# Gate products of a matrix-memory attention: sixteen gate columns streamed past held tokens instead of token columns past four strips of weights

## The chip, the cores and the metric

The kernel runs on one core of a Trainium2 chip. The metric is the device time in microseconds of one execution, as a median over runs. One core has TensorE (matrix products), VectorE, ScalarE, GpSimd and SyncE, which run their own queues of instructions and wait for each other by semaphores. A matrix product of TensorE is written as two operations: a load of the operand that is held in the array (up to 128 columns), and a matmul, in which the other operand's columns are streamed past it.

## The reference

Two layers of attention and feed-forward work on 16 sequences of 128 tokens with 256 features. The change touches only the gates of the first layer's attention:

```python
def _L0_xattn_ref(q, k, v, igate_kernel, igate_bias, fgate_kernel, fgate_bias):
    x = jnp.concatenate([q, k, v], axis=-1)        # q = layernorm(x), k = v = ctx_1024
    ig = x @ igate_kernel + igate_bias             # 768 x 8 each
    fg = x @ fgate_kernel + fgate_bias
    ...
    log_fg = jax.nn.log_sigmoid(fg)
    cs = cumsum(log_fg)
    log_D = (cs - cs.T)[1:, 1:] masked + ig.T
    D = exp(log_D - max_log_D)
    C = (q @ k.T / sqrt(32)) * D
    return C / (max(|sum C|, exp(-max_log_D)) + EPS) @ v
x = x + _L0_xattn_ref(_layernorm(x), ctx_1024, ctx_1024, ...)
x = x + _L0_ffn_ref(_layernorm(x), ...)            # 8 experts, top 2, capacity 320
x = x + _L1_xattn_ref(_layernorm(x), ctx_1024, ...)
x = x + _L1_ffn_ref(_layernorm(x), ...)            # three blocks, quantised weights and LoRA
```

## The kernel before

The whole computation is one program. Each engine has its own list of instructions, written out by hand in the order in which it runs them, and each instruction carries the semaphores it waits for. Nothing reorders them but the hand-written order.

The stage that the change touches is the first. A tile is one sequence, 128 tokens of 256 features; there are NB = 16 of them, in NG = 4 groups of G = 4. SyncE's queue issues the loads: the first two sequences of `x`, then for each group the rest of `x` (into `xres`) and after it the group's context, already transposed (into `ctxT`); then the context by tokens (`ctx_tok`), small constants and weights. VectorE takes the statistics of a group (`stats1`, L888 to L893), GpSimd makes the reciprocal root (L451), VectorE normalises a tile into `xn`, a ring of four inside `scratch` (`norm1`, L879). TensorE transposes the tile's two halves (`turn_x`, L1516), ScalarE copies the result out of PSUM into `xnT` (`copy_xT`, L573). VectorE does the statistics of group g+1 ahead of the normalising of group g.

The gates of a group (`gates`, L1540) are four products side by side. Each holds 32 columns of gate weights, of which 16 are real and 16 are zero (`gk_raw` and `gk_ctx`, zeroed by GpSimd at L423), and streams the group's 512 tokens past them. Two of the products are for the halves of `xnT`, two for those of `ctxT`; each writes a strip of 32 partitions of one PSUM bank. ScalarE copies the bank into `gates_sb` and adds the bias (`copy_gates`, L582). TensorE then turns this back, and sums the four strips, with one product for each tile whose held operand is 128 tokens of `gates_sb` and whose streamed operand is the 16 columns of `gate_sum` (`turn_gates`, L1549). VectorE copies the result for all 16 tiles at once (L921). In TensorE's order `gates` of a group stands two tiles after the group's last tile, and `turn_gates` two tiles later still.

A short serial part follows, on one tile of 128 by 128 gate values: two more transposes, the logarithm of the sigmoid, two scans along the tokens, a maximum, and the operands `neg_hi` and `neg_lo`. Then comes the attention's main loop over 32 half sequences (L1576 to L1606 on TensorE), which needs all of it.

A float32 product is shown by the trace as two records, each with its own load; a transpose is shown as one.

Of the kernel before, what the change touches and what calls it, by code (L numbers as in the profile page):

```python
# [12 lines left out]
P = 128  # L13
ALU = mybir.AluOpType
ACT = mybir.ActivationFunctionType
AX = mybir.AxisListType
# [12 lines left out]

def mega_kernel(nc, x, ctx, ctx_T, igate_kernel, igate_bias, fgate_kernel, fgate_bias, gate_w, gate_b,  # L30
                w1, w2, Wq, Wv, qweights_T, scales_T, biases, lora_a, lora_b_T, columns, out):
    NB, S, D = x.shape
    NH = igate_kernel.shape[1]
    HD = D // NH
    E, _, FF = w1.shape
# [4 lines left out]
    DC, FC = D // P, FF // P  # L40
    CAP = int(CAP_FACTOR * T / E)
    SLOTS = E * CAP
    G = 4
    NG = NB // G
    GT = G * P
# [7 lines left out]
    with ExitStack() as stack:  # L53
        def sb(name, shape, dt=F32):
            return stack.enter_context(nc.sbuf_tensor(name, shape, dt))
# [7 lines left out]
        def place(name, first, shape, dt=F32):  # L63
            return nc.alloc_sbuf_tensor_at(name, shape, dt, offset=first)

        def sem(name):
            return stack.enter_context(nc.semaphore(name))
# [16 lines left out]
        features, weights, raw, mixed = region("features", 48), region("weights", 32), region("raw", 16), region("mixed", 16)  # L84
        scale_sb = place("scale_sb", raw, [P, NL, DC, D])
        xnT = place("xnT", features, [P, DC, T])
        ctxT = place("ctxT", features + 32 * KB, [P, DC, T])
# [6 lines left out]
        wT_lo = sb("wT_lo", [P, NL, DC, D], F32R)  # L94

        STRIP = P // (2 * DC)
        gk_raw = sb("gk_raw", [P, 3 * DC, STRIP])
        gk_ctx = sb("gk_ctx", [P, DC, STRIP])
        gate_bias = sb("gate_bias", [P, 1])
        gate_sum = sb("gate_sum", [P, 2 * NH])  # L100
        router_w = sb("router_w", [P, DC, E])
# [9 lines left out]
        B2 = BV + DC  # L111
        NROWS = B2 + E * DC
        cols = sb("cols", [P, NROWS])


        ident = sb("ident", [P, P])
# [22 lines left out]
        rstd2 = sb("rstd2", [P, 2])  # L139
        gates_sb = place("gates_sb", mixed, [P, 2, GT])  # L140
        gates_tok = sb("gates_tok", [P, 2 * NH, NB])
# [106 lines left out]
        bank = [stack.enter_context(nc.psum_tensor(f"bank{i}", [P, 512], F32)) for i in range(8)]  # L248
# [4 lines left out]
        ctxT_in = [sem(f"ctxT_in{g}") for g in range(NG)]  # L253
# [17 lines left out]
        x_turned, x_copied = sem("x_turned"), sem("x_copied")  # L271
        gkctx_ready, gates_done, gates_copied = sem("gkctx_ready"), sem("gates_done"), sem("gates_copied")
        gates_tok_done, gates_tok_copied, gates_turned, split_ready = (
# [7 lines left out]
        qblk_ready, vaug_ready = [sem("qblk_even"), sem("qblk_odd")], sem("vaug_ready")  # L281
        gk_zeroed = sem("gk_zeroed")
        maxb_done, qk_done, exp_done, qblk_zeroed, c_ready, cv_done, heads_copied = (
# [34 lines left out]
        def _(sp):  # L318
# [4 lines left out]
            for g in range(NG):  # L323
                t = 2 if g == 0 else g * G
                sp.dma_start(xres[:, t:(g + 1) * G, :], xv[:, t:(g + 1) * G, :]).then_inc(x_in[g], 16)
                sp.dma_start(ctxT[:, :, g * GT:(g + 1) * GT], ctx_T[:, :, g * GT:(g + 1) * GT]).then_inc(ctxT_in[g], 16)
            for g in range(NG):
                sp.dma_start(ctx_tok[:, g * G:(g + 1) * G, :], cv[:, g * G:(g + 1) * G, :]).then_inc(ctx_in[g], 16)
            sp.dma_start(cols[:, :], columns).then_inc(cols_in, 16)
            sp.dma_start(la_sb[:, :, :], lora_a.rearrange("l r d -> r l d")).then_inc(ffnw_in, 16)  # L330
# [76 lines left out]
            for k in range(2):  # L407
                t = NB - G + k * G // 2
# [6 lines left out]
        def _(pool):  # L415
# [6 lines left out]

            pool.memset(gk_raw[:, :, :], 0.0).then_inc(gk_zeroed, 1)  # L423
            pool.memset(gate_bias[:, :], 0.0).then_inc(gk_zeroed, 1)
            pool.memset(ident[:, :], 0.0).then_inc(pool_step, 1)
# [137 lines left out]
        def _(act):  # L563
            act.wait_ge(gk_zeroed, 2)
            act.dma_start(gk_raw[:, :, 0:NH], igate_kernel.rearrange("(c p) h -> p c h", p=P)).then_inc(gk_in, 16)
            act.dma_start(gk_raw[:, :, NH:2 * NH], fgate_kernel.rearrange("(c p) h -> p c h", p=P)).then_inc(gk_in, 16)
            act.dma_start(gate_bias[0:NH, :], igate_bias.unsqueeze(1)).then_inc(gk_in, 16)
            act.dma_start(gate_bias[NH:2 * NH, :], fgate_bias.unsqueeze(1)).then_inc(gk_in, 16)


# [4 lines left out]

            def copy_gates(g):
                act.wait_ge(gates_done, g + 1)
                if g == 0:
                    act.wait_ge(gk_in, 64)
                elif g >= 2:  # L580
                    act.wait_ge(gates_tok_done, G * (g - 1))
                nc.scalar.activation(gates_sb[:, g % 2, :], bank[4 + g % 2][:, :],  # L582
                                     ACT.Identity, bias=gate_bias[:, 0:1]).then_inc(gates_copied, 1)

            for t in range(NB):
                copy_xT(t)
                if t % G == 2 and t >= G:
                    copy_gates(t // G - 1)
            copy_gates(NG - 1)

# [183 lines left out]
            for i in range(NB + TO_NORM):  # L774

                if TO_SCORE <= i < NB + TO_SCORE:
                    b = i - TO_SCORE
                    act.wait_ge(smax_ready, b + 1)
                    if b >= 2:
                        act.wait_ge(attn_turned, b - 1)  # L780
                    nc.scalar.activation(attn[:, b % 2, :], bank[b % 2][:, 0:P], ACT.Exp,
                                         bias=smax[:, 0, b % 2:b % 2 + 1],
# [73 lines left out]
        def _(dve):  # L856
            steps = [0]
            vec = nc.vector

            def step(ins):  # L860
                steps[0] += 1
                ins.then_inc(dve_step, 1)
# [19 lines left out]
            def stats1(g):  # L882
# [7 lines left out]
                for t in range(g * G, (g + 1) * G):  # L890
# [14 lines left out]
            link(vec.tensor_scalar(head_sel[:, :], head_sel_p[:, :], -1.0, None, ALU.mult))  # L905
            vec.tensor_reduce(gate_sum[:, :], ident[:, :].rearrange("p (k r) -> p r k", r=STRIP)[:, 0:2 * NH, :],
                              AX.X, ALU.add).then_inc(gkctx_ready, 1)
            for g in range(NG):
                if g + 1 < NG:
                    stats1(g + 1)  # L910
                for t in range(g * G, (g + 1) * G):
                    norm1(t)
                if g == 0:
                    dve.wait_ge(gk_in, 64)
                    vec.tensor_tensor(gk_ctx[:, :, :], gk_raw[:, DC:2 * DC, :], gk_raw[:, 2 * DC:3 * DC, :],
                                      ALU.add).then_inc(gkctx_ready, 1)
# [38 lines left out]
            gmax, fabs, lf, fl, fsum, key_gate, fm, lim = (gsc[:, k, :] for k in (1, 2, 0, 4, 5, 6, 7, 0))  # L955
            step(vec.tensor_copy(lf, fg))
            settle()
# [7 lines left out]
            settle()  # L965
            vec.tensor_tensor(key_gate, ig, fsum, ALU.subtract).then_inc(gsum_ready, 1)
            dve.wait_ge(gsum_ready, 1)
# [544 lines left out]
        def _(pe):  # L1512
# [15 lines left out]

            def gates(g):

                pe.wait_ge(x_copied, G * (g + 1))
                pe.wait_ge(ctxT_in[g], 16)
                if g == 0:
                    pe.wait_ge(gkctx_ready, 2)
                if g >= 2:
                    pe.wait_ge(gates_copied, g - 1)
                at = slice(g * GT, (g + 1) * GT)
                for k in range(2 * DC):
                    kernel, acts = (gk_raw, xnT) if k < DC else (gk_ctx, ctxT)
                    ins = mm(bank[4 + g % 2][k * STRIP:(k + 1) * STRIP, :], kernel[:, k % DC, :], acts[:, k % DC, at],  # L1540
                             start=True, stop=True)
                ins.then_inc(gates_done, 1)

            def turn_gates(g):

                pe.wait_ge(gates_copied, g + 1)
                for t in range(G):
                    at = (g * G + t) * 2 * NH
                    mm(bank[7][:, at:at + 2 * NH], gates_sb[:, g % 2, t * P:(t + 1) * P], gate_sum[:, :],  # L1549
                       start=True, stop=True).then_inc(gates_tok_done, 1)  # L1550

            for t in range(NB):
                turn_x(t)
                if t >= G and t % G == 1:
                    gates(t // G - 1)
                if t >= G and t % G == 3:
                    turn_gates(t // G - 1)
            gates(NG - 1)
            turn_gates(NG - 1)
            pe.wait_ge(gates_tok_copied, 1)  # L1560
# [370 lines left out]

_INS = ["x", "ctx_1024", "ctx_T", "L0_xattn_igate_kernel", "L0_xattn_igate_bias", "L0_xattn_fgate_kernel",
        "L0_xattn_fgate_bias", "L0_ffn_gate_w", "L0_ffn_gate_b", "L0_ffn_w1", "L0_ffn_w2",
        "L1_xattn_Wq", "L1_xattn_Wv", "qweights_T", "scales_T", "L1_ffn_biases", "L1_ffn_lora_a", "lora_b_T",
# [28 lines left out]
```

## Time and profile before

| | |
|---|---|
| median of 3 runs | 471.97 us (469.51 to 472.54) |
| profiled execution | 470.87 us |
| span of its trace | 469.1 us |
| TensorE matmul, busy | 404.5 us (86%) |
| TensorE load, busy | 333.8 us (71%) |
| VectorE, busy | 355.5 us (76%) |
| ScalarE, busy | 279.7 us (60%) |
| GpSimd, busy | 182.5 us (39%) |

Times within the trace are in microseconds from the start of the span. PE is TensorE's matmuls, PEld its loads, DVE VectorE, ACT ScalarE, POOL GpSimd, SP SyncE; a q behind a name is the engine's queue. The granted clock of TensorE is a share of its full 2.4 GHz: 1.00 is 2.4 GHz, 0.50 is 1.2 GHz. The 1.7 us between span and time lie around the program and are the same for any edit inside it.

### The profile page before, as it was taken

The page shows a single profiled execution, that of the slowest core. Times are in us where ns is not written, and L with a number is a line of the kernel's source. Part 1 is how long each engine was busy: PE and PEld are TensorE (multiplying, and loading weights), DVE is VectorE, ACT ScalarE, POOL GpSimd, SP SyncE. Part 2 cuts the span into 40 slices and gives each one's busy share as a digit, 9 for nine tenths or more (in the row PEclk, how much of TensorE's full clock was granted, in tenths as well). Part 3 has the DMA queues.
Part 4 walks back from the last instruction along what each step waited for, and adds up shares of the span by engine and source line. Part 5 has one row for each costly group of instructions (what it writes and reads, how often), then busy time and mean ns, then how long its engine had stood idle before and what let it go on. Part 6 is the DMA issues. An engine that isn't in the chain of part 4 may idle for free.

```text
span 469.1 us, 8137 instructions
## 1 busy us (share of the span) xinstructions
PE 404.5 (86%) x2436; PEld 333.8 (71%) x2444; DVE 355.5 (76%) x1168; ACT 279.7 (60%) x687; POOL 182.5 (39%) x189
## 2 busy tenths in 40 slices
PE   0757999999977699999999999678888789989994
PEld 0434777777635399999999999356676678879773
DVE  5726799999977367678676776168998789989985
ACT  1348988888424257566656753235765378688670
POOL 4310234877877200000000000488885366566620
PEclk9996999999975699999999999979999989999998
DMA  8997022111100424554646430222100000000014
GB/s 247 322 330 235 18 97 86 45 49 50 38 20 28 140 69 146 175 179 138 218 123 206 143 119 29 73 77 57 33 17 2 0 3 0 1 0 0 1 39 141
DMA packets 34135, 43.32 MB, mean 92 GB/s; under 512 B 4802, under 2 KB 28990, under 8 KB 34096
## 3 DMA queue, kind: packets, MB, share of 16 engines
q1 hardware_dynamic: 28768, 34.94, 23.7%
q0 software_dynamic: 3728, 7.86, 5.1%
q8 instruction: 19, 0.31, 0.3%
q10 hardware_dynamic: 1600, 0.05, 0.2%
q14 instruction: 20, 0.16, 0.1%
HBM read 34.46 MB, written 11.53 MB: 98 GB/s over the span
## 4 chain that ended last, share of the span: by engine, by line
PE 40%; DVE 18%; issue 15%; POOL 14%; ACT 8%; DMA 3%; DVEq 1%; SPq 1%; POOLq 0%; ACTq 0%
POOL gath L498 6%; PE bank L1516 5%; PE bank L1732 5%; PE bank L1734 4%; PE bank L1733 4%; PE bank L1591 3%; DVE w_lo L1143 3%; PE bank L1606 3%; POOL slots_dram L475 3%; PE bank L1579 2%; PE bank L1752 2%; PE bank L1751 2%; PE bank L1750 2%; POOL small L463 2%; DVE yb L1400 2%
## 5 line engine op out<-in xcount | busy, mean ns | idle before, releaser
L498 POOL DMA_INDIRECT gath<-experts_dram,dest x32 | 34.5, 1079 | 151.2 <-DMA experts_dram<-y_sb 143.3
L1516 PE MATMUL bank<-ident,scratch 128*128 128x128 f32 x112 | 22.9, 316 | 29.5 <-DVE scratch L879 13.6
L463 POOL TENSOR_TENSOR small<-small,mhalf 128x8 f32<-128x8 f32 x16 | 26.7, 1668 | 48.2 <-DVE small L1038 48.0
L1606 PEld LDWEIGHTS bank<-v_aug,scratch 128*128 128x128 f32 x256 | 33.1, 191 | 15.8 <-issue 9.2
L1732 PE MATMUL bank<-xT_hi,w_hi 128*128 128x320 f32 x128 | 41.8, 326 | 2.1 <-issue 1.1
L1516 PEld LDWEIGHTS bank<-ident,scratch 128*128 128x128 f32 x112 | 13.3, 155 | 40.1 <-issue 14.7
L728 ACT ACTIVATE h_ring<-bank,b_cur 128x320 f32<-128x320 f32 x64 | 33.0, 528 | 14.6 <-PE bank L1734 13.3
L1750 PE MATMUL bank<-h_hi,w_hi 128*128 128x320 f32 x128 | 40.3, 315 | 0.0
L1733 PE MATMUL bank<-xT_lo,w_hi 128*128 128x320 f32 x128 | 40.2, 314 | 0.0
L1734 PE MATMUL bank<-xT_hi,w_lo 128*128 128x320 f32 x128 | 40.2, 314 | 0.0
L509 POOL TENSOR_TENSOR hg_lo<-xnT,hg_hi 128x512 fp32r<-128x512 f32 x24 | 31.0, 1296 | 23.2 <-ACT hg_hi L767 23.2
L1752 PE MATMUL bank<-h_lo,w_hi 128*128 128x320 f32 x128 | 39.5, 309 | 0.0
L1751 PE MATMUL bank<-h_hi,w_lo 128*128 128x320 f32 x128 | 39.5, 309 | 0.0
L645 ACT ACTIVATE scratch<-bank,gT 128x128 f32<-128x128 f32 x128 | 36.3, 366 | 2.8 <-PE bank L1579 1.9
L475 POOL DMA_INDIRECT slots_dram<-xn,dest x32 | 34.4, 1074 | 8.4 <-issue 8.1
L1591 PE MATMUL bank<-scratch,ctxT 128*128 128x512 f32 x64 | 34.3, 618 | 0.0
L1606 PE MATMUL bank<-v_aug,scratch 128*128 128x33 f32 x256 | 31.7, 268 | 0.0
L1781 PE MATMUL bank<-wT_hi,hg_hi 128*128 (+1 forms) x96 | 29.0, 302 | 1.2 <-POOL hg_lo L509 0.9
L1260 DVE TENSOR_TENSOR h_lo<-h_ring,h_hi 128x320 fp32r<-128x320 f32 x64 | 29.6, 483 | 0.0
L1266 DVE CAST h_hi<-h_ring 128x320 fp32r<-128x320 f32 x48 | 15.3, 321 | 17.1 <-ACT h_ring L728 17.1
L825 ACT ACTIVATE a_f<-bank,affine 128x512 f32<-128x512 f32 x24 | 18.6, 777 | 15.5 <-PE bank L1516 12.4
L1782 PE MATMUL bank<-wT_lo,hg_hi 128*128 (+1 forms) x96 | 27.7, 288 | 0.0
(213 smaller groups left out, 1255.6 us busy)
## 6 DMA issues: line engine op xcount, KB each, us to landing
w_raw<-in_L_ffn_w SPq DMA_DIRECT2D x16, 1024.0 KB, 5.5
slots_dram<-zero_row POOLq DMA_DIRECT2D x1, 2560.0 KB, 14.3
ctxT<-in_ctx_T SPq DMA_DIRECT2D x4, 512.0 KB, 8.4
ctx_tok<-in_ctx SPq DMA_DIRECT2D x4, 512.0 KB, 10.5
xin<-slots_dram SPq DMA_DIRECT2D x8, 256.0 KB, 5.2
experts_dram<-y_sb SPq DMA_DIRECT2D x8, 256.0 KB, 4.8
xres<-in_x SPq DMA_DIRECT2D x3, 512.0 KB, 9.1
wraw<-in_qweights_T SPq DMA_DIRECT2D x6, 256.0 KB
```

The costliest lines, as they stand in the source:

```text
L475: pool.indirect_dma_start(out=slots_dram[:, :], out_offset=bass.IndirectOffsetOnAxis(ap=dest[:, b, k:k + 1], axis=0), in_=xn2[:, b % 8, :] ...
L498: pool.indirect_dma_start(out=gath[:, b % 4, k, :], out_offset=None, in_=experts_dram[:, :], in_offset=bass.IndirectOffsetOnAxis(ap=dest[: ...
L645: nc.scalar.activation(decay[:, u % 2, h, :], bank[u % 2][:, h * P:(h + 1) * P], ACT.Exp, bias=gT[:, col:col + 1]).then_inc(exp_done, 1)
L1516: return pe.transpose(dst, src, ident[0:n, 0:n])
L1591: mm(bank[2 + u % 2][:, :], ctxT[:, u % 2, b * P:(b + 1) * P], qblk[:, u % 4, :, :].rearrange("p h i -> p (h i)"), start=True, stop=True). ...
L1606: ins = mm(bank[4 + b % 2][:, hh * HA:(hh + 1) * HA], cmat[:, u % 2, h, :], v_aug[:, b % 2, hh, :], start=True, stop=True)
L1732: mm(dst, w1_hi[:, c, fs], xT_hi[:, c, :], start=(c == 0), stop=False)
L1733: mm(dst, w1_hi[:, c, fs], xT_lo[:, c, :], start=False, stop=False)
L1734: ins = mm(dst, w1_lo[:, c, fs], xT_hi[:, c, :], start=False, stop=(c == DC - 1))
L1750: mm(dst, w2_hi[:, f, cs], h_hi[:, f, :], start=(f == 0), stop=False)
L1751: mm(dst, w2_lo[:, f, cs], h_hi[:, f, :], start=False, stop=False)
L1752: ins = mm(dst, w2_hi[:, f, cs], h_lo[:, f, :], start=False, stop=(f == FC - 1))
```

## The change

The gates of a tile become one accumulation of four float32 products into the tile's 16 columns of bank 7. In each, 128 tokens of `ctxT` or `xnT` are held and the 16 gate columns of `gk_ctx` or `gk_raw` are streamed. What comes out has tokens on the partitions, so `copy_gates`, `gates_sb`, `gate_sum` and `turn_gates` are gone. The biases are now added by VectorE from two columns of `cols`, in the instructions that read the turned gates from PSUM. The two gate kernels are joined on the host into one array of 16 columns, loaded by one DMA without zeroing, in place of four. SyncE's queue issues all of `x` first, then all of `ctxT`, then `cols`, then `ctx_tok`.

```diff
             for g in range(NG):
                 t = 2 if g == 0 else g * G
                 sp.dma_start(xres[:, t:(g + 1) * G, :], xv[:, t:(g + 1) * G, :]).then_inc(x_in[g], 16)
+            for g in range(NG):
                 sp.dma_start(ctxT[:, :, g * GT:(g + 1) * GT], ctx_T[:, :, g * GT:(g + 1) * GT]).then_inc(ctxT_in[g], 16)
+            sp.dma_start(cols[:, :], columns).then_inc(cols_in, 16)
             for g in range(NG):
                 sp.dma_start(ctx_tok[:, g * G:(g + 1) * G, :], cv[:, g * G:(g + 1) * G, :]).then_inc(ctx_in[g], 16)
-            sp.dma_start(cols[:, :], columns).then_inc(cols_in, 16)
...
-            pool.memset(gk_raw[:, :, :], 0.0).then_inc(gk_zeroed, 1)
-            pool.memset(gate_bias[:, :], 0.0).then_inc(gk_zeroed, 1)
...
-            act.wait_ge(gk_zeroed, 2)
-            act.dma_start(gk_raw[:, :, 0:NH], igate_kernel.rearrange("(c p) h -> p c h", p=P)).then_inc(gk_in, 16)
...
+            act.dma_start(gk_raw[:, :, :], gate_kernels.rearrange("(c p) h -> p c h", p=P)).then_inc(gk_in, 16)
...
             for t in range(NB):
                 copy_xT(t)
-                if t % G == 2 and t >= G:
-                    copy_gates(t // G - 1)
-            copy_gates(NG - 1)
...
-            vec.tensor_reduce(gate_sum[:, :], ident[:, :].rearrange("p (k r) -> p r k", r=STRIP)[:, 0:2 * NH, :],
-                              AX.X, ALU.add).then_inc(gkctx_ready, 1)
...
-            step(vec.tensor_copy(lf, fg))
+            dve.wait_ge(cols_in, 16)
+            step(vec.tensor_scalar(lf, fg, cols[:, GF:GF + 1], None, ALU.add))
...
-            vec.tensor_tensor(key_gate, ig, fsum, ALU.subtract).then_inc(gsum_ready, 1)
+            vec.scalar_tensor_tensor(out=key_gate, in0=ig, scalar=cols[:, GI:GI + 1], in1=fsum,
+                                     op0=ALU.add, op1=ALU.subtract).then_inc(gsum_ready, 1)
...
+            def gates(t):
+
+                pe.wait_ge(ctxT_in[t // G], 16)
+                if t == 0:
+                    pe.wait_ge(gkctx_ready, 1)
+                pe.wait_ge(x_copied, t + 1)
+                at, ts = t * 2 * NH, slice(t * P, (t + 1) * P)
                 for k in range(2 * DC):
...
+                    kernel, acts = (gk_ctx, ctxT) if k < DC else (gk_raw, xnT)
+                    ins = mm(bank[7][:, at:at + 2 * NH], acts[:, k % DC, ts], kernel[:, k % DC, :],
+                             start=(k == 0), stop=(k == 2 * DC - 1))
+                ins.then_inc(gates_tok_done, 1)
+
+            begun = 0
             for t in range(NB):
                 turn_x(t)
...
+                for u in range(begun, t - 3 if t < 2 * G else t - 1):
+                    gates(u)
+                    begun = u + 1
+            for u in range(begun, NB):
+                gates(u)
```

TensorE's order at the start of the program, before the change; x12 of the first row are the transposes of tiles 0 to 5:

```order
1 L1516 MATMUL bank<-ident,scratch 128x128 x12
2 L1540 MATMUL bank<-xnT,gk_raw 32x512 x2
3 L1540 MATMUL bank<-ctxT,gk_ctx 32x512 x2
4 L1516 MATMUL bank<-ident,scratch 128x128 x4
5 L1549 MATMUL bank<-gate_sum,gates_sb 128x16 x4
6 L1516 MATMUL bank<-ident,scratch 128x128 x4
7 L1540 MATMUL bank<-xnT,gk_raw 32x512 x2
8 L1540 MATMUL bank<-ctxT,gk_ctx 32x512 x2
```

A group of four tiles has four wide products and four narrow ones, and eight transposes around them.

The same place after the change; L1493 is the transpose, L1515 the product of a tile's gates:

```order
1 L1493 MATMUL bank<-ident,scratch 128x128 x10
2 L1515 MATMUL bank<-gk_ctx,ctxT 128x16 x2
3 L1515 MATMUL bank<-gk_raw,xnT 128x16 x2
4 L1493 MATMUL bank<-ident,scratch 128x128 x2
5 L1515 MATMUL bank<-gk_ctx,ctxT 128x16 x2
6 L1515 MATMUL bank<-gk_raw,xnT 128x16 x2
7 L1493 MATMUL bank<-ident,scratch 128x128 x2
8 L1515 MATMUL bank<-gk_ctx,ctxT 128x16 x2
9 L1515 MATMUL bank<-gk_raw,xnT 128x16 x2
```

From tile 4 on, each tile's two transposes are followed by four narrow products of a tile further back; behind the last transposes stand the products of the last two tiles. The wide products are gone, and of narrow ones there are 64 in place of 16.

SyncE's queue before:

```order
1 L322 DMA xres<-in_x 128x2x256
2 L325 DMA xres<-in_x 128x2x256
3 L326 DMA ctxT<-in_ctx_T 128x2x512
4 L325 DMA xres<-in_x 128x4x256
5 L326 DMA ctxT<-in_ctx_T 128x2x512
6 L325 DMA xres<-in_x 128x4x256
```

And after:

```order
1 L317 DMA xres<-in_x 128x2x256
2 L320 DMA xres<-in_x 128x2x256
3 L320 DMA xres<-in_x 128x4x256 x3
4 L322 DMA ctxT<-in_ctx_T 128x2x512 x4
5 L323 DMA cols<-in_columns 128x110
6 L325 DMA ctx_tok<-in_ctx 128x4x256 x4
```

Group 1 of `x` has 512 KB less ahead of it, group 2 1 MB less, group 3 1.5 MB less; what comes behind `ctxT` keeps its place but for `cols`.

## Rows read from the trace of the kernel before

**Rows 1.** The chain that ended last, in order of time: start, length, what.

```profile
9.75 1.42 DVE bst L888 x4
...
15.52 1.12 PE bank L1516 x4
16.63 1.86 PE bank L1540 x8
...
21.71 1.00 PE bank L1540 x8
...
30.22 0.69 ACT gates_sb L582
...
30.96 1.08 PE bank L1549 x8
32.06 0.44 DVE gates_tok L921
...
39.14 1.42 PE bank L1579 x2
...
43.74 0.46 PE bank L1579 x2
```

**Rows 2.** The timeline of the first group's start: start, length, engine, line, operation, idle time before.

```profile
7.73 0.26 DVE L906 TENSOR_REDUCE gate_sum<-ident 128x16 f32<-128x64 f32 x1
9.75 1.41 DVE L888 BATCH_NORM_STATS2 bst<-xres 128x6 f32<-128x256 f32 x4 [1.76 <-DMA xres<-in_x]
```

**Rows 3.** The same window's DMA, in slices of 2 us from 0 on.

```profile
GB/s 4 247 243 332 290 385 380 367 351 347 274 172 200 326 337 382 396 384 284 223 226 229 188 167 26 0 0 0 0 0 0 0 8 78 420 366 189 0 0 4
```

**Rows 4.** TensorE's timeline, transposes and wide products, early and later.

```profile
12.24 1.94 PE L1516 MATMUL bank<-ident,scratch 128*128 128x128 f32 x8 [12.24 <-DVE scratch L879]
16.56 1.07 PE L1540 MATMUL bank<-xnT,gk_raw 128*32 128x512 f32 x2
20.17 1.06 PE L1549 MATMUL bank<-gate_sum,gates_sb 128*128 128x16 f32 x8 [0.70 <-ACT gates_sb L582]
21.64 0.62 PE L1540 MATMUL bank<-xnT,gk_raw 128*32 128x512 f32 x2
25.04 0.63 PE L1516 MATMUL bank<-ident,scratch 128*128 128x128 f32 x4
```

**Rows 5.** The timeline of L1628, two products with 128 columns held and 8 streamed.

```profile
124.94 0.61 PE L1628 MATMUL bank<-router_w,work 128*128 128x8 f32 x4
124.94 0.52 PEld L1628 LDWEIGHTS bank<-router_w,work 128*128 128x128 f32 x4 [0.33 <-issue]
142.14 0.93 PEld L1628 LDWEIGHTS bank<-router_w,work 128*128 128x128 f32 x4 [0.70 <-ACT work L665]
142.14 1.02 PE L1628 MATMUL bank<-router_w,work 128*128 128x8 f32 x4 [0.46 <-ACT work L665]
```

**Rows 6.** The group of line L1628: shortest, median and longest record in ns.

```profile
L1628 PE MATMUL bank<-router_w,work x64: 170/256/383, 65.4 to 142.8; 128*128 128x8 f32 x64
```

**Rows 7.** Stretches: length, busy time (count) of PE, PEld, DVE, ACT, POOL, then granted clock.

```profile
18.00:20.00 2.00, 1.47 (x8) 0.71 (x4) 1.34 (x8) 0.85 (x2) 1.11 (x1) 1.00 1.10 347
...
32.00:34.00 2.00, 0.46 (x3) 0.20 (x2) 1.35 (x5) 0.31 (x2) 0.00 (x0) 0.73 1.04 396
...
126.00:128.00 2.00, 2.00 (x14) 1.44 (x13) 1.94 (x16) 0.74 (x3) 1.59 (x3) 1.00 0.09 30
128.00:130.00 2.00, 0.54 (x5) 0.35 (x4) 1.43 (x8) 0.33 (x1) 2.00 (x2) 0.62 0.10 34
...
134.00:136.00 2.00, 2.00 (x4) 0.76 (x4) 1.00 (x2) 0.00 (x0) 1.82 (x3) 0.67 0.00 0
```

**Rows 8.** TensorE's timeline around these stretches.

```profile
125.41 1.06 PE L1606 MATMUL bank<-v_aug,scratch 128*128 128x33 f32 x8
...
126.65 1.13 PE L1666 MATMUL bank<-lbT,la_sb 32*128 32x256 f32 x4
...
131.15 5.68 PE L1652 MATMUL bank<-ctxT,wv_sb 128*128 128x512 f32 x8
```

More of the change, by code:

```diff
@@ L27, with mega_kernel @@
 MASKED = -1.0e30
-def mega_kernel(nc, x, ctx, ctx_T, igate_kernel, igate_bias, fgate_kernel, fgate_bias, gate_w, gate_b,
+def mega_kernel(nc, x, ctx, ctx_T, gate_kernels, gate_w, gate_b,
                 w1, w2, Wq, Wv, qweights_T, scales_T, biases, lora_a, lora_b_T, columns, out):
     NB, S, D = x.shape
-    NH = igate_kernel.shape[1]
+    NH = gate_kernels.shape[1] // 2
     HD = D // NH
@@ L94, in mega_kernel @@
         wT_lo = sb("wT_lo", [P, NL, DC, D], F32R)
[L96 to L100, printed above, removed]
+        gk_raw = sb("gk_raw", [P, 3 * DC, 2 * NH])
+        gk_ctx = sb("gk_ctx", [P, DC, 2 * NH])
         router_w = sb("router_w", [P, DC, E])
@@ L111, in mega_kernel @@
         B2 = BV + DC
-        NROWS = B2 + E * DC
+        GI, GF = B2 + E * DC, B2 + E * DC + 1
+        NROWS = GF + 1
         cols = sb("cols", [P, NROWS])
@@ L139, in mega_kernel @@
         rstd2 = sb("rstd2", [P, 2])
-        gates_sb = place("gates_sb", mixed, [P, 2, GT])
         gates_tok = sb("gates_tok", [P, 2 * NH, NB])
@@ L271, in mega_kernel @@
         x_turned, x_copied = sem("x_turned"), sem("x_copied")
-        gkctx_ready, gates_done, gates_copied = sem("gkctx_ready"), sem("gates_done"), sem("gates_copied")
+        gkctx_ready = sem("gkctx_ready")
         gates_tok_done, gates_tok_copied, gates_turned, split_ready = (
@@ L281, in mega_kernel @@
         qblk_ready, vaug_ready = [sem("qblk_even"), sem("qblk_odd")], sem("vaug_ready")
-        gk_zeroed = sem("gk_zeroed")
         maxb_done, qk_done, exp_done, qblk_zeroed, c_ready, cv_done, heads_copied = (
@@ L563, in _ @@
         def _(act):
-            act.wait_ge(gk_zeroed, 2)
-            act.dma_start(gk_raw[:, :, 0:NH], igate_kernel.rearrange("(c p) h -> p c h", p=P)).then_inc(gk_in, 16)
-            act.dma_start(gk_raw[:, :, NH:2 * NH], fgate_kernel.rearrange("(c p) h -> p c h", p=P)).then_inc(gk_in, 16)
-            act.dma_start(gate_bias[0:NH, :], igate_bias.unsqueeze(1)).then_inc(gk_in, 16)
-            act.dma_start(gate_bias[NH:2 * NH, :], fgate_bias.unsqueeze(1)).then_inc(gk_in, 16)
+            act.dma_start(gk_raw[:, :, :], gate_kernels.rearrange("(c p) h -> p c h", p=P)).then_inc(gk_in, 16)
             def copy_xT(t):
@@ L574, in copy_xT @@
                                bank[t % 4][:, 0:D].rearrange("p (c s) -> p c s", c=DC)).then_inc(x_copied, 1)
[L576 to L583, printed above, removed]
             for t in range(NB):
                 copy_xT(t)
-                if t % G == 2 and t >= G:
-                    copy_gates(t // G - 1)
-            copy_gates(NG - 1)
             def copy_vT(g):
@@ L913, in _ @@
                 if g == 0:
-                    dve.wait_ge(gk_in, 64)
+                    dve.wait_ge(gk_in, 16)
                     vec.tensor_tensor(gk_ctx[:, :, :], gk_raw[:, DC:2 * DC, :], gk_raw[:, 2 * DC:3 * DC, :],
@@ L1527, in turn_x @@
                 ins.then_inc(x_turned, 1)
[L1529 to L1537, printed above, removed]
-                for k in range(2 * DC):
[L1539 to L1550, printed above, removed]
+            def gates(t):
[4 more added lines that the diff above has]
+                at, ts = t * 2 * NH, slice(t * P, (t + 1) * P)
+                for k in range(2 * DC):
+                    kernel, acts = (gk_ctx, ctxT) if k < DC else (gk_raw, xnT)
[3 more added lines that the diff above has]
+            begun = 0
             for t in range(NB):
                 turn_x(t)
[L1554 to L1559, printed above, removed]
+                for u in range(begun, t - 3 if t < 2 * G else t - 1):
[3 more added lines that the diff above has]
+                gates(u)
             pe.wait_ge(gates_tok_copied, 1)
@@ L1929, in _ @@
             block_steps(NBLK - 1, True)
-_INS = ["x", "ctx_1024", "ctx_T", "L0_xattn_igate_kernel", "L0_xattn_igate_bias", "L0_xattn_fgate_kernel",
-        "L0_xattn_fgate_bias", "L0_ffn_gate_w", "L0_ffn_gate_b", "L0_ffn_w1", "L0_ffn_w2",
+_INS = ["x", "ctx_1024", "ctx_T", "gate_kernels", "L0_ffn_gate_w", "L0_ffn_gate_b", "L0_ffn_w1", "L0_ffn_w2",
         "L1_xattn_Wq", "L1_xattn_Wv", "qweights_T", "scales_T", "L1_ffn_biases", "L1_ffn_lora_a", "lora_b_T",
@@ L1953 @@
     vectors = ("L0_ffn_b1", "L1_ffn_ln_gamma", "L1_ffn_ln_beta", "L1_ffn_biases", "L1_xattn_bq", "L1_xattn_bv", "L0_ffn_b2")
-    laid["columns"] = np.concatenate([np.reshape(inputs[v], (-1, P)) for v in vectors]).T
+    biases = [np.repeat(inputs[v], n_seq)[None, :] for v in ("L0_xattn_igate_bias", "L0_xattn_fgate_bias")]
+    laid["columns"] = np.concatenate([np.reshape(inputs[v], (-1, P)) for v in vectors] + biases).T
+    laid["gate_kernels"] = np.concatenate([inputs["L0_xattn_igate_kernel"], inputs["L0_xattn_fgate_kernel"]], axis=1)
     for name in _INS:
```

## The prediction

> **What bounds the kernel now.** Of the whole program only the first stage is touched, so I read the chain of waits first, from the start to where the attention's main loop takes over at 39.14 us [rows 1]. The reader is to see there that the stage is one path: VectorE's statistics of group 1 at 9.75, the transposes of tiles 4 and 5 at 15.52, then TensorE's and ScalarE's gate work in turns, until the last narrow product ends at 32.04 and VectorE copies the gates at 32.06. Everything behind that is serial to 39.14, and the main loop that follows is bound by TensorE itself (its pieces stand back to back in the chain, and TensorE is busy for 86% of the span). So a microsecond more or less until the copy at 32.06 is a microsecond of the time, and nothing later is idle enough to swallow it.
>
> The timeline of the start comes second, for what the chain waits for: VectorE is free from 7.99 (7.73 + 0.26) and waits 1.76 us for group 1 of `x` [rows 2].
>
> Third comes the question at which of TensorE's two clocks the stage runs. The granted clock says 1.00 from the beginning [rows 7], but the durations contradict it: the same wide product takes 1.07 us at 16.56 and 0.62 at 21.64, and eight transposes take 1.94 at 12.24 where four take 0.63 at 25.04 [rows 4]. The early ones are those of 1.2 GHz. TensorE came to 2.4 GHz between the wide products of 16.6 to 18.5 and the narrow ones of 20.17.
>
> **The change part by part.**
>
> *The loads of x first.* Group 1 of `x` loses the 512 KB of `ctxT` that stood ahead of it. Between 2 and 8 us the queue moves 243 to 332 GB/s, on average 274 [rows 3], so it lands 1.9 us sooner, 7.85 in place of 9.75. VectorE has lost L906 and is free at 7.73, so it takes this whole. The later groups come 1 MB and 1.5 MB sooner and are not waited for now. From the statistics at 9.75 to the transposes of tile 4 at 15.52 are 5.8 us of VectorE, GpSimd and TensorE that the change leaves alone, so the transposes of tile 4 go from 15.52 to 13.6. The bounds are 13.5 (VectorE free at 7.73) and 15.5 (no gain). `ctxT` of group 0 now comes behind all of `x`: 2.5 MB of queue, which by the same row are through at about 11 us, before it is needed. `cols` comes earlier than now, and what stands behind it moves by its few kilobytes alone.
>
> *What goes from ScalarE and the others.* Four copies, the last of 0.69 us [rows 1], and two memsets go. That copy is on the path (30.22), and the others partly, as the chain alternates between TensorE and ScalarE. They are not a term of their own, since I build the new end from TensorE's work; what matters is that nothing else is left there. ScalarE's `copy_xT` now lags by two tiles or more and hides behind the products. The bias moves into instructions that were there already, with the same number of elements: nothing.
>
> *The new gate products.* There are 16 tiles of 4 products, each of two records, 128 records, each with a load of 128 columns. Before, a group had 8 records side by side in about 1.0 us and 8 narrow ones in 1.06 [rows 1, 4]. What does a narrow record cost? The nearest row is L1628, the same form with 8 columns streamed. At the higher clock four of them take 0.61 us, the last 0.256 to 0.28 long, so one starts every (0.61 - 0.27)/3 = 0.112 us; L1549, with exactly 16 columns, gives (1.06 - 0.26)/7 = 0.114. At the lower clock, at 142.14, four take 1.02 with a longest record of 0.383: (1.02 - 0.38)/3 = 0.213. The load goes with the clock: four take 0.52 there and 0.93 here [rows 4 to 6]. A transpose is also one load of 128 columns and costs the same, about 0.11 and 0.213 (0.63 for four, 1.94 for eight [rows 4]). So a tile's gates are 8 x 0.112 = 0.89 us at 2.4 GHz and 8 x 0.213 = 1.71 at 1.2 GHz, and its two transposes 0.22 and 0.43. TensorE has no gaps from tile 4 on: it needs 1.1 or 2.1 us for a tile, and VectorE 0.35 for a tile's statistics [rows 2] and about as much for its normalising, so TensorE sets the end.
>
> - At 1.2 GHz throughout: 12 x 0.43 + 16 x 1.71 = 32.5 us, from 13.6 to 46.1, and 0.15 for the last record to run out: 46.2.
> - At 2.4 GHz throughout: 12 x 0.22 + 16 x 0.89 = 16.9, to 30.5, and 30.7 with the run-out.
>
> *Which clock?* This is the whole prediction. In the kernel before, the rise came right after 1.9 us of wide products that fill all 128 columns of the array in four strips. The change removes exactly these. Elsewhere in the trace the clock rises during or right after long runs of wide, full products (in 134 to 136, inside the 5.68 us of L1652 that begin at 131.15) and falls after narrow ones: at 32 to 34 us, after eight narrow records at 30.96, though in that place TensorE was partly idle; and in 128 to 130, after a stretch in which it was busy all the time, 2.00 of 2.00 us, but from 124.94 on with L1628 (8 columns streamed), L1606 (33 columns) and L1666 (32 rows) [rows 5, 7, 8]. The loads were dense there too (1.44 of 2.00). That row decides for me: busy with narrow products did not keep the clock up, so I see nothing that would raise it from the lower level, where the new stage begins. I take 1.2 GHz throughout.
>
> The Trainium skill (TensorE: Matmul & The Clock Gate, LDWEIGHTS) gives the load's time as its columns divided by 1.2 GHz, which would be 107 ns at either clock, an estimate of 16 x 8 x 0.107 = 13.7 us for the gates. By this the lower clock would cost the stage little, and it is a rival below. The trace agrees at the higher clock (0.112) and not at the lower (0.213).
>
> *The sum.* End of the gate products: 46.2 against 32.04, +14.2. The two transposes behind them now run at the lower clock too: +0.2. The main loop begins at the lower clock now as well (two products take 1.42 at 39.14 and 0.46 at 43.74 [rows 1]) and gets the higher one some 4 us in; here it would begin at the lower clock too, and may get it a little sooner or later: 0, with 0.7 either way, half of the shift in a rise that came 4.2 us after the start of L1652's run at 131.15 and may come 1.4 us off that. Against the profiled execution: 470.87 + 14.4 = 485.3. That execution is 1.1 us under the median of the runs (471.97), so I say **485.5**. The bounds: no gain from the loads, +1.9; VectorE's limit, -0.1; a start every 0.205 to 0.22 us in place of 0.213, 152 starts, 1.1 either way; the median's offset +1.1. That gives 482.5 to 489.
>
> **The rivals.**
>
> *The clock rises where it does now.* For it: TensorE is without a gap in the new stage, more so than before, and the loads are dense. Against it: the row of 126 to 128. By 19.3 us, about where it rises now, 5.7 of the 32.5 us at the lower price are done, 17.5%; the rest is 0.825 x 16.9 = 13.9, and the end is 33.4 with the run-out, +1.3: 472.2. That is no measurable change. It decides for "not slower" from a rise at about 25 us or sooner (11.4 us at the lower clock leave 0.65 x 16.9 = 11.0, end 36.1, +4.1).
>
> *The load keeps its speed at the lower clock.* Records then start every 0.11 us in spite of the clock, with transposes at 0.213: 12 x 0.43 + 16 x 0.89 = 19.4, end 33.1, +1.1: 472.0. The four loads in 0.93 us speak against it. The skill's rule named above would give this; the trace does not agree.
>
> *The clock rises midway.* Half of the work then goes at each price, 16.2 + 8.5 = 24.7, end 38.4, +6.4: 477. Nothing in the rows speaks for it but that TensorE is busier here than in any narrow stretch of the trace.
>
> *The change brings what its words promise:* the high clock from the start of dense work, the copies gone, the loads sooner: 30.7 against 32.04, -1.3, 469.5. Even this is not 1% faster. To be more than 1% faster the stage would have to end at 27.3, with TensorE's 16.9 us begun at 10.4, before tile 4 exists.
>
> **How the numbers follow.** The lower clock throughout gets 0.80. A rise as now gets 0.09, loads that keep their speed 0.02, a rise midway 0.06, the full promise 0.03. Without the midway case the range would hold just under 8 in 10, since some of the likeliest case lies beyond its own bounds, so it goes from 477 to 490. About 1% is what a measurement can tell: up to 476.7 counts as the same. The promise, the early rise and the loads that keep their speed fall there (0.14), the lower clock and nearly all of the midway case above it: slower 0.85; faster 0.01.
>
> **What would show it.** In the profile after: group 1's statistics begin near 7.9; the transposes of tile 4 near 13.6; the records of the gate products start 0.213 us apart, four products in about 1.7 us, with no raise of the granted clock before the main loop; TensorE without a gap from 13.6 to 46; VectorE's copy of the gates at 46.3; the main loop at 53.5. The durations, not the granted clock, must be read there, as the latter may say 1.00 as now. It is wrong if four products take 0.9 us anywhere before 35 us, if TensorE waits for `ctxT` (then the load order is what costs), or if the end of the stage moves and the time does not.

## The result and the profile after

The changed kernel takes 483.72 us (median of 4 runs, 481.56 to 485.08) against 472.25 beside it: 1.024 times the time before, with a 95% interval of 1.017 to 1.031, so 8 to 15 us longer. The prediction said 485.5, within 477 to 490. Every ratio here and below leaves out executions more than 1.5% above the fastest of the same kernel, and every median takes all of them in.

First the chain of waits after, over the stage that was changed, which answers to [rows 1] and [rows 2]: start, length, what. L1493 is the transpose, L1515 the narrow gate product, L1547 the main loop's first wide product.

```profile
7.32 1.42 DVE bst L865 x4
...
13.04 0.69 PE bank L1493 x2
13.73 1.52 PE bank L1515 x8
15.25 0.51 PE bank L1493 x2
...
39.44 4.95 PE bank L1515 x24
44.41 0.44 DVE gates_tok L896
...
53.91 0.85 PE bank L1547 x2
...
56.02 0.46 PE bank L1547 x2
```

VectorE takes up group 1 at 7.32 in place of 9.75, the transposes of tile 4 run at 13.04 in place of 15.52, and from there on the chain knows nothing but TensorE until VectorE copies the gates at 44.41, where it was 32.06. ScalarE has gone from the path, as the change meant. The stage starts 2.5 us sooner and ends 12.3 us later.

Next TensorE's timeline for one tile in that stage and for products late in it, to be held beside [rows 5]:

```profile
15.34 0.98 PEld L1515 LDWEIGHTS bank<-gk_ctx,ctxT 128*128 128x128 f32 x4
...
17.12 0.67 PE L1493 MATMUL bank<-ident,scratch 128*128 128x128 f32 x2
17.58 0.87 PE L1515 MATMUL bank<-gk_ctx,ctxT 128*128 128x16 f32 x4
18.29 1.01 PE L1515 MATMUL bank<-gk_raw,xnT 128*128 128x16 f32 x4
...
43.36 1.01 PE L1515 MATMUL bank<-gk_raw,xnT 128*128 128x16 f32 x4
```

Four narrow records in 1.01 us is the price of the lower clock (1.02 in [rows 5], where the higher one gave 0.61), and it holds to the last product at 43.36. Four loads (PEld) take 0.98 us, as against 0.93 and 0.52 in [rows 5]. The granted clock must not be read for this, as the next rows show (stretch, its length, busy time of PE with its count, granted clock):

```profile
26.00:28.00 2.00, 2.00 (x12) 1.00 1.12 308
42.00:44.00 2.00, 2.00 (x12) 1.00 0.55 182
```

They say 1.00 where every duration is that of 1.2 GHz. The record reads 1.00 until the first change that it holds. In this execution that is the rise near 55 us, seen in the chain where a pair of L1547 goes from 0.85 us at 53.91 to 0.46 at 56.02.

The two profiled executions differ by 10.7 us (481.56 and 470.87), though the stage ends 12.3 us later and the main loop runs 12.3 us later throughout. Near the end the execution after caught up by some 2 us. In the execution before, the clock was at its lower level from 377.7 to some 381 us:

```profile
378.00:380.00 2.00, 1.89 (x9) 0.50 0.00 0
380.00:382.00 2.00, 2.00 (x14) 0.73 0.00 0
```

At the same place of the program, some 12 us later, the execution after kept it:

```profile
390.00:392.00 2.00, 1.37 (x11) 1.00 0.00 0
```

That is one execution of each, and why one kept the clock there and the other did not is not shown. The other three runs after took 483.6 to 485.1. The medians, 11.5 us apart, are the better measure.

### The profile page after: what moved, and what is told of

Read it like the earlier page. It is cut to its first block, busy times and chain, and to the rows that moved or that the text cites. A ratio compares the mean times of both kernels' runs of the same rounds, so it can differ in the third digit from the quotient of the medians.

```text
span 479.8 us, 8274 instructions
## 1 busy us (share of the span) xinstructions
PE 420.4 (88%) x2508; PEld 356.4 (74%) x2508; DVE 355.7 (74%) x1167; ACT 277.4 (58%) x683; POOL 181.6 (38%) x187
## 4 chain that ended last, share of the span: by engine, by line
PE 43%; DVE 18%; POOL 14%; issue 14%; ACT 7%; DMA 3%; DVEq 1%; SPq 0%; POOLq 0%; ACTq 0%
PE bank L1493 6%; POOL gath L492 5%; PE bank L1515 5%; PE bank L1700 4%; PE bank L1702 4%; PE bank L1701 4%; PE bank L1559 4%; DVE w_lo L1120 3%; PE bank L1574 3%; POOL slots_dram L469 3%; PE bank L1718 2%; PE bank L1720 2%; PE bank L1719 2%; PE bank L1547 2%; POOL small L457 2%
## 5 line engine op out<-in xcount | busy, mean ns | idle before, releaser
L1493 PE MATMUL bank<-ident,scratch 128*128 128x128 f32 x112 | 26.2, 339 | 27.9 <-DVE scratch L856 11.1
L1493 PEld LDWEIGHTS bank<-ident,scratch 128*128 128x128 f32 x112 | 15.6, 180 | 35.0 <-DVE scratch L1320 12.5
L503 POOL TENSOR_TENSOR hg_lo<-xnT,hg_hi 128x512 fp32r<-128x512 f32 x24 | 31.1, 1300 | 23.5 <-ACT hg_hi L744 23.5
L1700 PEld LDWEIGHTS bank<-xT_hi,w_hi 128*128 128x128 f32 x128 | 24.7, 193 | 4.1 <-DVE w_lo L1120 2.8
```

The lines of the kernel that those rows point to most:

```text
L1493: return pe.transpose(dst, src, ident[0:n, 0:n])
L1700: mm(dst, w1_hi[:, c, fs], xT_hi[:, c, :], start=(c == 0), stop=False)
```

## The experiments

The theory: the stage is a row of 128 narrow records and the transposes on TensorE, and their price is that of 1.2 GHz because nothing in the stage raises or keeps the clock. The rivals: the number of records by itself, the new order of the loads, or waits on other engines.

### Half of the products

```diff
-                for k in range(2 * DC):
+                for k in range(DC, 2 * DC):
```

with `start` moved to `k == DC`. The gates then lack the context's part.

> The changed kernel without the two gate products of ctxT in each tile, so the gates lack the context's part; 64 of the 128 records are gone. Theory (TensorE's records at 1.2 GHz are the whole cost of the stage): 64 x 0.2 us less, 12 to 13.6, so the stage ends near 31.5 in place of 44.4 and the time is 470 to 472, level with the kernel before, with twice its half of the gates missing. Rival (part of the cost is waits on VectorE or ScalarE): the stage gets less than 12 us shorter, 474 or more.

It took 469.76 us, 0.995 times the kernel before (0.992 to 0.998). The chain:

```profile
12.91 0.69 PE bank L1493 x2
13.60 0.67 PE bank L1515 x4
...
28.21 2.39 PE bank L1515 x12
```

The last product ends at 30.6 in place of 44.4: 64 records fewer and 13.8 us less, of which 0.1 lies in the start, so 0.213 us a record. So the length of the stage is TensorE's records, and waits on other engines have no part in it. This does not tell yet whether a record costs that much because of the clock.

### The old order of the loads

SyncE's two loops over the groups were made one again, as they were before.

> The changed kernel with SyncE's old order of loads (x and ctxT in turns). Theory: TensorE is the bound from tile 4 on, so its dense work starts 2 to 2.5 us later (15.5 in place of 13.04) and the time is 2 to 2.5 us longer, 486. Rival (part of the loss comes from the new load order): the time is the same or shorter.

486.61 us (485.25 to 487.43), 1.030 times the kernel before (1.022 to 1.038) and 2.9 us over the changed kernel's own median from the other set of runs. The chain:

```profile
13.09 1.42 DVE bst L864 x4
...
15.49 0.69 PE bank L1492 x2
```

And VectorE's timeline of the same execution, the statistics of groups 1 and 2:

```profile
9.06 1.40 DVE L864 BATCH_NORM_STATS2 bst<-xres 128x6 f32<-128x256 f32 x4 [1.87 <-DMA xres<-in_x]
...
13.09 1.40 DVE L864 BATCH_NORM_STATS2 bst<-xres 128x6 f32<-128x256 f32 x4 [0.62 <-DMA xres<-in_x]
```

Tile 4 is turned at 15.49, 2.45 us after the 13.04 of the changed kernel. The load order is no part of the loss; within the held form it earns its 2.5 us. Group 1 was taken up at 9.06 here, where the kernel before, with its loads issued in the same order, had it at 9.75 [rows 2]. The step at 13.09 is group 2's statistics, which stand ahead of tile 4's normalising and which here waited 0.62 us for their own load, so the earlier start of group 1 was lost again.

### The new order alone, with the strips kept

The kernel before, with SyncE's loop split in two.

> The kernel before with one edit: SyncE issues all of x ahead of all of ctxT. The gate products stay in four strips. Theory (the load order helps by itself and has nothing to do with the loss): group 1's statistics start near 7.5 in place of 9.75 and the tiles behind it come 2 us sooner, so the stage ends up to 2 us sooner, 470 to 472 beside 472; less if the early part then only waits longer at the lower clock. Rival (context now comes late and the products wait for it): no gain or up to 1 us of loss, and TensorE shown waiting for ctxT.

473.45 us is the median of ten executions, and the ratio is 0.998 (0.993 to 1.003): no change that can be told from none. The profiled execution took 476.01 us and is one of four that took 476; the other six lie between 467.8 and 474.0, with a median of 469.3. Its chain, L1517 the transposes, L1541 the wide products, L1550 the narrow ones:

```profile
7.61 1.32 DVE bst L889 x4
...
13.28 1.11 PE bank L1517 x4
14.39 1.87 PE bank L1541 x8
...
17.93 1.89 PE bank L1550 x8
...
32.54 1.91 PE bank L1541 x8
...
37.14 0.44 DVE gates_tok L922
```

Group 1 comes 2.1 us sooner here too, and the transposes of tile 4 begin at 13.28. But the strips' wide products take some 1.9 us for eight to the end of the stage, as the 1.86 at 16.63 of [rows 1], and so do the narrow ones; in the kernel before they went on to 1.00 and 1.08. This execution never left 1.2 GHz in the stage, and VectorE copied the gates at 37.14 in place of 32.06. So the strips do not get the higher clock by themselves in every execution. What the earlier loads are worth with the strips is not shown by this trace.

It shows something else, which the theory above leaves out. From the transposes of tile 4 to the copy of the gates, the strips at the lower clock took 23.9 us (13.28 to 37.14), the held form at the same clock 31.4 (13.04 to 44.41), and the kernel before, which reached the higher clock on the way, 16.5 (15.52 to 32.06). So of the 14.8 us by which the changed stage is longer, 7.5 are there with the clock the same, and 7.3 go with the clock. Each is one execution, so this split is an estimate.

### Wide products ahead of the stage

Twelve products that nobody uses, 512 columns of bfloat16 each into bank 6, where TensorE has nothing to do yet.

```diff
+            def fill(n):
+                for _ in range(n):
+                    mm(bank[6][:, :], ident_bf[:, :], causal_bf[:, :, :].rearrange("p h i -> p (h i)"),
+                       start=True, stop=True)
+            fill(12)
             begun = 0
             for t in range(NB):
                 turn_x(t)
```

> The changed kernel with 12 wide bfloat16 products (128 columns held, 512 streamed, into bank 6 that nobody reads then) put on TensorE ahead of the first transpose, where it idles for x; they compute nothing that is used. Question: does a dense stage of narrow products keep a higher clock once it has it? Theory (narrow products don't keep it, as at 126 to 130 us of the kernel before): the clock rises before or near tile 4 and falls again some microseconds into the stage, so the stage ends 2 to 4 us sooner than 44.4, 480 to 482. Rival (the lower level was only never left, and dense loads would hold the higher one): the stage runs through at 2.4 GHz and ends near 30.5, 470.

482.80 us (482.07 to 483.59), 1.023 times the kernel before (1.016 to 1.030). That is about 1 us under the changed kernel, where I had hoped for 2 to 4. The stretches, as above:

```profile
12.00:14.00 2.00, 1.08 (x9) 0.92 1.04 390
14.00:16.00 2.00, 2.00 (x12) 0.50 1.10 352
```

And the timeline of the first tiles of the stage, L1521 being the unused product:

```profile
4.81 5.30 PE L1521 MATMUL bank<-causal_bf,ident_bf 128*128 128x512 bf16 x12 [4.81 <-POOL ident_bf L440]
...
13.19 0.52 PE L1515 MATMUL bank<-gk_ctx,ctxT 128*128 128x16 f32 x4
...
14.77 0.87 PE L1515 MATMUL bank<-gk_ctx,ctxT 128*128 128x16 f32 x4
```

The clock was up for the first four narrow products, which took 0.52 us as against 0.87 for the same four a tile later, and it fell at 13.7, after the transposes and a pause of 1.79 us. The higher level was there for little of the stage, and VectorE copies the gates at 43.62 in place of 44.41. From then on nearly 30 us of TensorE without a gap did not raise it again. That much is as the theory says. That a dense row of loads would hold the clock once it is high is not settled by this run, since the fall came after a pause.

### Two wide products behind each tile's gates

```diff
                 ins.then_inc(gates_tok_done, 1)
+                fill(2)
```

> As the run before, and in addition two such unused wide products behind each tile's four gate products, 32 more. They add 32 x 0.43 = 13.7 us of TensorE at 1.2 GHz and 6.8 at 2.4. Theory (the clock is the loss): the wide products keep the higher clock, a tile costs 0.22 + 0.89 + 0.43 = 1.54 us, the stage ends near 36.9 in place of 44.4 although TensorE does more, and the time is near 476. Rival (the number of records is the loss and the clock no part of it): the stage ends at 51 to 58 and the time is 490 to 497.

493.11 us (492.67 to 493.31), 1.044 times the kernel before (1.037 to 1.051). My expectation of 476 was wrong, and the number is the rival's. The timeline, L1508 the unused products and L1520 the gates, tells why:

```profile
13.30 0.52 PE L1520 MATMUL bank<-gk_ctx,ctxT 128*128 128x16 f32 x4
13.66 0.60 PE L1520 MATMUL bank<-gk_raw,xnT 128*128 128x16 f32 x4
14.11 0.59 PE L1508 MATMUL bank<-causal_bf,ident_bf 128*128 128x512 bf16 x2
...
17.46 0.87 PE L1520 MATMUL bank<-gk_ctx,ctxT 128*128 128x16 f32 x4
18.17 1.01 PE L1520 MATMUL bank<-gk_raw,xnT 128*128 128x16 f32 x4
19.03 1.01 PE L1508 MATMUL bank<-causal_bf,ident_bf 128*128 128x512 bf16 x2
```

At 2.4 GHz the first tile's gates take 0.52 and 0.60 us for their four records each. At 17.46 and after it they take 0.87 and 1.01, and the two unused products 1.01 in place of 0.59: the clock has fallen, by the granted clock at 14.8, and it stays down to the end of the stage. Here too the fall comes within 2 us of a pause of TensorE, one of 1.92 us that ended at 13.02. Two unused products a tile neither held the clock nor raised it again, so they only cost. The theory's step "the wide products keep the higher clock" failed; that the clock sets the price did not.

### Six of them

The same with `fill(6)`.

> The changed kernel with 12 unused wide bfloat16 products ahead of the transposes and six behind each tile's gate products, where the run before had two. Two did not hold the higher clock. Theory (the clock sets the price of a narrow record, and enough wide work between them holds it): records start every 0.11 us, a tile costs 0.22 + 0.89 + 6 x 0.213 = 2.4 us, the stage ends near 50 and the time is about 488, less than the 493 of the run with two, although it has 64 wide products more. Rival (nothing holds the clock in this stage, or a record costs 0.2 anyway): 16 tiles of 0.43 + 1.6 + 2.56 at the lower clock, end near 85, 522.

490.18 us (489.88 to 491.99), 1.042 (1.039 to 1.045): 2.9 us less than with two, with 64 more unused products on TensorE. The chain in the middle of the stage (L1508 unused, L1520 gates):

```profile
16.32 1.52 PE bank L1520 x8
...
23.57 0.80 PE bank L1520 x8
...
50.56 0.80 PE bank L1520 x8
```

The same eight records take 1.52 us at 16.32 and 0.80 from 23.57 to 50.56 (0.96 in one place). The granted clock agrees:

```profile
16.00:18.00 2.00, 2.00 (x11) 0.50 1.10 348
20.00:22.00 2.00, 2.00 (x12) 0.60 1.16 227
22.00:24.00 2.00, 2.00 (x16) 1.00 1.22 151
```

It was down behind the first tile, where it fell at 14.8 as with two products, came back near 21.6 and, by the products' durations, stayed to the end of the stage. So what six did and two did not is to raise it again. One instruction form, one kernel, two clocks, and the price goes from 0.19 to 0.10 us a record. The rival that takes the clock out of the matter falls here: the records are as many as before and cost half. That their number costs too is the estimate under the strips with x first.

### The strips with the clock up

What these runs point to is the old form of the gates, whose wide products are real work, with x first and the clock raised ahead of it. Three kernels, each adding to the last. The first is the kernel before with x issued first and `fill(12)` ahead of the transposes.

> The kernel before (four strips) with x issued first and 12 unused wide products on TensorE ahead of the first transpose. In the profile of strips with x first, the stage ran at 1.2 GHz to the end (narrow products 1.89 us for eight, last one done near 37) where the kernel before had 2.4 GHz from 19.3 on. Theory: the clock is up before tile 4 and the strips keep it, as they did from 19.3 to 32.9; the stage ends near 28 in place of 32 and the time is 466 to 469. Rival (the strips too lose it again): no gain over strips_x_first, 470 to 474.

468.56 us median, 0.995 times the kernel before (0.991 to 0.999), which can't be told from the 0.998 of the strips with x first alone. Its chain:

```profile
15.13 1.87 PE bank L1541 x8
...
18.42 1.06 PE bank L1550 x8
...
30.32 0.44 DVE gates_tok L922
```

The time is in the range expected, but the step did not hold: the clock was down again before tile 4, whose wide products took 1.87 us, and came back near 17. The stage ended at 30.3 and not near 28. The second adds unused products in the serial part:

```diff
+            fill(13)
             pe.wait_ge(gsum_ready, 1)
             turn(bank[4][:, 0:P], gsc[:, 6, :]).then_inc(glim_turned, 1)
+            fill(8)
```

> As the run before, and 13 and 8 unused wide products in the two idle stretches of TensorE between the gates and the main loop. Theory: the main loop starts at 2.4 GHz in place of 1.2, which gives back half of the 3 to 4 us that it spends at the lower clock: another 1.5 to 2 us, 464 to 467, and no dependence on when the clock happens to rise. Rival (the unused products get in the way of the transposes of the serial part): no further gain, or up to 1 us of loss.

466.93 us median, 0.988 (0.986 to 0.991). Its chain, L1550 the narrow products, L1600 a product of the main loop:

```profile
17.01 1.89 PE bank L1550 x8
...
23.22 1.07 PE bank L1550 x8
...
40.44 0.86 PE bank L1600 x2
```

The narrow products at 17.01 still ran at the lower clock and those from 23.22 on at the higher; the stage ended at 31.1, and the main loop began at the full clock (a pair of L1600 takes 0.86 us). The third fills the waits inside the stage as well:

```diff
             def turn_gates(g):
+                fill(3)
                 pe.wait_ge(gates_copied, g + 1)
...
             for t in range(NB):
+                if t == G:
+                    fill(3)
                 turn_x(t)
```

> The four strips with x issued first and unused wide products ahead of the stage and in the serial part, and now also three of them at each place in the stage where TensorE waits for ScalarE's copy of the gates, and three ahead of tile 4. In the run without these the clock fell at 15.0 us and was back at 21.9, and a group's narrow products took 1.89 us there in place of 1.07. Theory: with the waits filled the clock stays up from the first rise, the stage ends 2 to 3 us sooner (28 in place of 31), and the time is 1 to 3 us under the run without, 463 to 466. Rival (the fill lies in the path, since each wait has only 0.8 us to cover and three products take 0.64 at 2.4 GHz but 1.28 at 1.2): no gain, or 1 us of loss, 467 to 468.

465.27 us median (464.51 to 466.60), 0.983 (0.978 to 0.989). It was measured beside 473.17 for the kernel before, where the other two stood beside 470.96; against that it would be 1.2% in place of 1.7%. The chain, with L1556 the narrow products and L1546 the wide ones:

```profile
13.34 0.76 PE bank L1517 x4
14.10 1.00 PE bank L1546 x8
...
16.52 1.06 PE bank L1556 x8
...
27.31 1.08 PE bank L1556 x8
...
37.69 0.86 PE bank L1603 x2
```

Every product of the stage and of the main loop behind it runs at 2.4 GHz. The gates are there at 28.4 where the kernel before had them at 32.06 and the changed one at 44.41. TensorE computes the same and 48 products besides that nobody reads, and the kernel is 1.2 to 1.7% faster. The pause ahead of tile 4, behind which the clock fell in the held kernels and in the second of these three, and during which it fell in the first, is filled here down to 1.2 us, and the clock did not fall.

## Why the prediction held

- **The bound.** That a microsecond in this stage is one of the time was right: 12.3 us at the end of the stage, 12.3 through the main loop.
- **The loads.** Said: group 1 1.9 us sooner, tile 4 at 13.6. Measured: statistics at 7.32, tile 4 at 13.04, so 2.5 us. The old order costs 2.45 us in the trace and 2.9 in the median. The term was 0.6 too small. The bound on it failed as well: VectorE was said to be free at 7.73 and was free at 7.3, as the statistics of group 0 were done sooner, so 13.04 lies below the 13.5 that was given as the earliest.
- **The price of a narrow record.** Said 0.213 us at the lower clock. Between the gates of tiles that follow each other it is that (four in 1.01 us with the last record running out), and the half kernel gives it again. Where two transposes stand between, ten records take 2.03 us (0.51 + 1.52 in the chain) and not 2.14. Twelve tiles of this make some 1.2 us, the other part by which the sum was too large: 31.3 us of dense work where I had 32.5.
- **The clock.** Said: nothing in the new stage raises it. That was right, and it was the largest term: with six unused products between the tiles the clock came back and the records cost 0.10. The row on which it was put bears less than was said: the clock fell at 128.5, in a pause of TensorE of 0.37 us from 128.32 on, and not while it was busy. The nearly 30 us without a rise in the kernel with wide products ahead are the better evidence. Of the kernel before, the granted clock alone (1.00 from the start) would have said the opposite; the durations did not. That the strips' wide products are what raises it there is argued only: in the profiled execution with x first the same products did not.
- **The main loop.** Its first products ran at the lower clock as before, for a little over 3 us in place of some 4, within the 0.7 either way allowed for in the time. Where the 1.4 us behind that 0.7 comes from, the prediction does not say.
- **The total.** The sum said +14.4 us; the chain shows +12.3 and the medians +11.5. The stage is the part that was mis-sized, by 1.8 us: 44.4 in place of 46.2, of which 0.6 are the loads and 1.2 the records. That 485.5 lies as near to 483.72 as it does is in part luck. The medians' offset of 1.1 us on top of 485.3 gives 486.4, and only 0.2 of it was added, without a reason. The bounds as they are listed also reach from 483.4 to 490.1 and not from 482.5 to 489. The measured time lies within either.
- **The rivals.** The early rise would have needed 0.9 us for a tile's eight records; they took 1.5 to 1.7. The load that keeps its speed fell with it: four loads took 0.98 us. What the change promised, the copies gone and the loads sooner, came true in each of its parts, and was worth less than the clock and the added records cost together. By the estimate above the clock makes about half of what the stage has become longer. At the higher clock too the held form has little to offer: the prediction's sum puts it at 16.9 us, and the strips took 15.1 at that clock throughout (13.34 to 28.41 in the last kernel). A held stage wholly at 2.4 GHz was not run.

Two things stay open. One is why the strips reach the higher clock between 18.5 and 20.2 us in the execution of the kernel before and nowhere in the stage in that of the strips with x first, though TensorE's work is the same. The other is whether the narrow stage would hold a clock that is high when it begins without a pause: the run that tried it had one.

## What to carry to other kernels

Swapping the held and the streamed operand saves the copy and the turn, but here it traded wide products for narrow ones, and more of them. Count the records and price them at both clocks, from a row of the same form at each; then ask which work around them raised the clock, and whether it is what the edit removes. A TensorE that is 100% busy with narrow products may be running at half speed, and unused wide products in its waits can be worth their time where they cover idle time.

## What the runs showed of the hardware that I had not expected

The granted clock has no level before its first change: it reads 1.00 for some 55 us in the changed kernel while every duration is that of 1.2 GHz. Thirty microseconds in which TensorE had no gap and was loading throughout (14 to 44 us of the changed kernel) did not raise the clock, and two 512-column products a tile did not either, where six did. With the same order of issue, group 1 of `x` was taken up by VectorE at 9.75 us in one execution and at 9.06 in another. And a narrow product that follows a transpose comes cheaper at the lower clock: four in 0.87 us there, 1.01 after their like.
